# Feed-forward kernel: down products of a whole body in one run of 32 matmuls, and the stores and gathers reordered to suit

## What was changed

From the third body on, TensorE runs no down product in the first three tiles of a body. Behind the seventh gate product (the first one of the fourth tile) it runs all four of the body before, 32 matmuls in a row. In the last body the run stands behind the first gate product of the second tile and has three products; the fourth follows after the last up product. The third body also still has, in its first tile, the last down product of the first body. The run uses four PSUM buffers, two of them ones that the first body alone used. VectorE does the four scaled adds together in the fourth tile, and the four dequantizing factors of a body in one instruction instead of four. SyncE issues the gather of a tile only after the store of the next tile's blocks, with one semaphore for each of the two block buffers.

```diff
-        dequant = sb("dequant", [P, TILES + 1], F32)
+        dequant = sb("dequant", [P, TILES], F32)
+        end_dequant = sb("end_dequant", [P, TILES], F32)
...
-        blocks_stored = sem("blocks_stored")
+        blocks_stored = [sem(f"blocks_stored{n}") for n in range(2)]
...
-        ends_y = {(last_body, 0): y_ps[0], (last_body, 1): spare_ps, (last_body, 2): val_ps[0],
-                  (last_body, TILES - 1): val_ps[1]}
+        RUN_TILE, LAST_RUN_TILE = TILES - 1, 1
+        run_y = [y_ps[0], y_ps[1], setup_ps, spare_ps]
+        ends_y = [y_ps[0], y_ps[1], val_ps[0], val_ps[1]]
 
         def y_of(i, j):
-            return ends_y[i, j] if isinstance(i, int) and (i, j) in ends_y else y_ps[j % 2]
+
+            if static(i) == 0:
+                return y_ps[j % 2]
+            return ends_y[j] if static(i) == last_body else run_y[j]
...
+            def body(i, load, last, late_row=True):
+
+                store_blocks(i, 0, True)
+                if late_row:
+                    store_row((i - 1) * ROWS - 1)
+                store_blocks(i, 1, True)
+                gather_blocks(i, 0, True)
+                if not last:
+                    store_blocks(i, 2, True)
+                    if load:
                         load_rows(i + 2)
                         load_columns(i + 2)
-                    if not by_tensor:
-                        gather_blocks(i * TILES + j, j, not first)
+                gather_blocks(i, 1, True)
+                if not last:
+                    gather_blocks(i, 2, True)
+                    store_blocks(i, 3, True)
+                store_row((i - 1) * ROWS)
+                if not last:
+                    gather_blocks(i, 3, True)
...
-            def down_product(i, j, reused):
+            def down_product(i, j, results):
                 pe.wait_ge(turned[j], 16 * QUADS * (i + 1))
-                if reused:
-                    pe.wait_ge(y_done, i * TILES + j - 1)
+                if results is not None:
+                    pe.wait_ge(y_done, results)
...
-            def body(i, last, second=False):
+            def down_run(i, tiles):
+                for n in range(tiles):
+                    down_product(i, n, i * TILES if n == 0 else None)
+
+            def body(i, last, second=False, third=False):
                 for j in range(TILES):
...
                     gate_half(i, j, 0)
+                    if not second and not last and j == RUN_TILE:
+                        down_run(i - 1, TILES)
                     val_half(i, j, 0)
                     gate_half(i, j, 1)
 
                     if last and j == TILES - 1:
-                        down_product(*before(i - 1, j), True)
                         near_transposes()
                     elif second and j >= 1:
...
-                        down_product(i - 1, j - 1, j == TILES - 1)
-                    elif not second:
-                        down_product(*before(i - 1, j), True)
+                        down_product(i - 1, j - 1, 1 if j == TILES - 1 else None)
+                    elif third and j == 0:
+                        down_product(i - 2, TILES - 1, 2)
+                    elif last and j == LAST_RUN_TILE:
+                        down_run(i - 1, TILES - 1)
...
-            with pe.Fori(2, last_body) as i:
+            body(2, False, False, True)
+            with pe.Fori(3, last_body) as i:
                 body(i, False)
...
-            def row_results(j, column):
-
-                nc.vector.tensor_scalar(dequant[:, column:column + 1], rowmax[:, j:j + 1], down_factor[:, :],
+            def row_results(factors):
+
+                nc.vector.tensor_scalar(factors[:, :], rowmax[:, :], down_factor[:, :],
                                         None, ALU.mult).then_inc(dequant_ready, 1)
...
-            def body(i, last):
+            def body(i, last, third=False):
                 for j in range(TILES):
                     early_turn = last and j in (1, 2)
                     h_half(i, j, 0)
+                    if early_turn:
+                        turn_blocks(*before(i, j), True)
                     if j == 0:
+                        row_results(dequant)
                         scaled_parts(i, 1, True)
...
                         if not early_turn:
                             turn_blocks(*before(i, j), True)
-                        result(*before(i - 1, j))
-                        dve.wait_ge(y_done, i * TILES + j - TILES)
-                        row_results((j - 1) % TILES, (j - 1) % TILES)
+                        if third and j == 0:
+                            result(i - 2, TILES - 1)
+                        if j == (LAST_RUN_TILE if last else RUN_TILE):
+                            result(i - 1, 0)
+                            result(i - 1, 1)
+                            if not last:
+                                result(i - 1, 2)
+                                result(i - 1, 3)
+                        if last and j == LAST_RUN_TILE + 1:
+                            result(i - 1, 2)
```

More of the change, by code:

```diff
@@ L278, in store_blocks, with gather_blocks @@
                     wait_alone(sp, turned[j], 16 * QUADS * i, sp_passed)
-                sp.dma_start(block_rows[j], h_blocks[:, j % 2, :]).then_inc(blocks_stored, 16)
-            def gather_blocks(t, j, reused):
+                sp.dma_start(block_rows[j], h_blocks[:, j % 2, :]).then_inc(blocks_stored[j % 2], 16)
+            def gather_blocks(i, j, reused):
                 if reused:
-                    wait_alone(sp, y_ready, t - TILES + 1, sp_passed)
-                wait_alone(sp, blocks_stored, 16 * (t + 1), sp_passed)
+                    wait_alone(sp, y_ready, (i - 1) * TILES + j + 1, sp_passed)
+                wait_alone(sp, blocks_stored[j % 2], 16 * (i * (TILES // 2) + j // 2 + 1), sp_passed)
                 for q in range(QUADS):
@@ L290, in gather_blocks, with first_body @@
                         .then_inc(turned[j], 16)
-            def body(i, first, load, last, late_row=True):
-                for j in range(TILES):
-                    by_tensor = last and j >= TILES - 2
-                    if not by_tensor:
[L296 to L302, removed]
+            def first_body():
+                store_blocks(0, 0, False)
+                gather_blocks(0, 0, False)
+                store_blocks(0, 1, False)
+                load_rows(2)
+                load_columns(2)
+                gather_blocks(0, 1, False)
+                store_blocks(0, 2, False)
+                store_blocks(0, 3, False)
+                gather_blocks(0, 2, False)
+                gather_blocks(0, 3, False)
+            def body(i, load, last, late_row=True):
[7 more added lines that the diff above has]
+                    if load:
                         load_rows(i + 2)
                         load_columns(i + 2)
-                    if not by_tensor:
-                        gather_blocks(i * TILES + j, j, not first)
+                gather_blocks(i, 1, True)
[5 more added lines that the diff above has]
+                    gather_blocks(i, 3, True)
             for k in range(K):
@@ L320, in _ @@
             load_columns(1)
-            body(0, True, True, False, False)
-            body(1, False, True, False, False)
+            first_body()
+            body(1, True, False, False)
             with sp.Fori(2, bodies - 2) as i:
-                body(i, False, True, False)
-            body(bodies - 2, False, False, False)
-            body(bodies - 1, False, False, True)
+                body(i, True, False)
+            body(bodies - 2, False, False)
+            body(bodies - 1, False, True)
             store_row(batches - ROWS - 1)
@@ L469, in last_val_half @@
                 pe.wait_ge(h_ready, HALVES * (bodies * TILES - 1))
+                pe.wait_ge(y_done, last_body * TILES - 1)
                 for out, part in zip(last_val_ps, LAST_PARTS):
                     up_product(out, TILES - 1, 2 * c + 1, part, last_val_ready)
-            def down_product(i, j, reused):
+            def down_product(i, j, results):
                 pe.wait_ge(turned[j], 16 * QUADS * (i + 1))
-                if reused:
-                    pe.wait_ge(y_done, i * TILES + j - 1)
+                if results is not None:
+                    pe.wait_ge(y_done, results)
                 rows = h_q[:, j, :].rearrange("p (g t e) -> p e g t", g=QUADS, e=HALVES)
@@ L531, in _ @@
             body(1, False, True)
-            with pe.Fori(2, last_body) as i:
+            body(2, False, False, True)
+            with pe.Fori(3, last_body) as i:
                 body(i, False)
             body(last_body, True)
-            down_product(last_body - 1, TILES - 1, True)
-            down_product(last_body, 0, True)
+            down_product(last_body - 1, TILES - 1, None)
+            down_product(last_body, 0, None)
             low = low_half((TILES - 1) % 2)
@@ L551, in _ @@
                 mm.then_inc(last_turned[c], 1)
```

(31 more changed lines are left out.)

## What the kernel has to compute

```
# x: (16, 256, 256) f32, cond: (16, 64), norm_w: (256, 64), up_w: (2048, 256), down_w: (256, 1024)
scale = cond @ norm_w.T + 1.0
ms = mean(x * x, axis=-1, keepdims=True)
h = x * (scale[:, None, :] * rsqrt(ms + 1e-6))
val, gate = split(h @ up_w.T, 2, axis=-1)
h = val * gelu(gate)                    # exact gelu, 1024 columns
hq = round_clip(h * 127 / rowmax|h|) / (127 / rowmax|h|)        # a factor for each token
wq = clip(round(down_w / mean|down_w|), -1, 1) * mean|down_w|
y = hq @ wq.T + x
```

## The kernel as it stood

| | |
|---|---|
| Time, median of 3 runs | 217.46 us (217.35 to 219.53) |
| The profiled execution's own time | 216.64 us |
| Its span | 214.8 us |
| PE busy | 210.9 us (98%) |
| DVE busy | 184.8 us (86%) |
| ACT busy | 143.8 us (67%) |
| POOL busy | 24.1 us (11%) |
| Chain that ended last | PE 98% |
| Down matmuls, x232 | 30.2 us busy, 274 ns of one |
| Up matmuls of one kind (gate, hi x hi), x108 | 42.0 us busy, 389 ns of one |

### One profiled run, no edit

One profiled execution on the slowest core, in us unless ns is written; L12 is line 12 of the kernel. 1 busy time (PEld: TensorE's weight loads), 2 busy tenths in 40 slices (PEclk: granted clock), 3 DMA queues, 4 the chain that ended last, 5 costly groups with the idle time before them and its releaser, 6 DMA issues.

```text
span 214.8 us, 4258 instructions
## 1 busy us (share of the span) xinstructions
PE 210.9 (98%) x1064; PEld 170.2 (79%) x1064; DVE 184.8 (86%) x412; ACT 143.8 (67%) x208; POOL 24.1 (11%) x121
## 2 busy tenths in 40 slices
PE   7999999999999999999999999999999999999994
PEld 3888788888878888878888888888887888887884
DVE  2669999999899998999788997889789897998875
ACT  4376999998657967568557785469764685775421
POOL 1000231002300050002300041000500014000000
DMA  5994003854477457845784548525583353445345
GB/s 146 309 356 178 2 3 88 269 109 92 103 238 187 98 146 209 230 98 147 187 253 98 146 94 248 142 67 143 139 265 73 90 142 79 129 98 144 77 84 191
DMA packets 75196, 31.67 MB, mean 147 GB/s; under 512 B 64560, under 2 KB 65968, under 8 KB 75056
## 3 DMA queue, kind: packets, MB, share of 16 engines
q1 hardware_dynamic: 74752, 31.15, 53.8%
q10 hardware_dynamic: 432, 0.39, 0.6%
HBM read 19.47 MB, written 12.06 MB: 147 GB/s over the span
## 4 chain that ended last, share of the span: by engine, by line
PE 98%; DVE 0%; issue 0%
PE val_ps L453 34%; PE gate_ps L453 34%; PE y_ps L479 12%; PE gate_ps L401 4%; PE y_ps L401 3%; PE val_ps L401 3%; PE setup_ps L453 2%; PE spare_ps L453 1%; PE setup_ps L401 1%; PE spare_ps L401 1%; PE y_ps L394 1%; PE val_ps L557 0%; PE spare_ps L479 0%; PE val_ps L542 0%; PE y_ps L528 0%; PE spare_ps L528 0%
## 5 line engine op out<-in xcount | busy, mean ns | idle before, releaser
L575 ACT ACTIVATE gelu<-gate_ps,rs 128x512 f32<-128x512 f32 x58 | 39.0, 674 | 45.3 <-PE gate_ps L453 40.6
L773 DVE TENSOR_TENSOR h<-val_ps,gelu 128x512 f32<-128x512 f32 x57 | 39.2, 688 | 10.7 <-PE val_ps L453 7.9
L453 PE MATMUL val_ps<-up_hi,xs_hi 128*128 128x512 f32 (+1 forms) x108 | 44.1, 408 | 0.0
L453 PE MATMUL val_ps<-up_hi,xs_lo 128*128 128x512 f32 (+1 forms) x108 | 42.1, 390 | 0.0
L453 PE MATMUL val_ps<-up_lo,xs_hi 128*128 128x512 f32 (+1 forms) x108 | 42.0, 389 | 0.0
L453 PE MATMUL gate_ps<-up_hi,xs_hi 128*128 128x512 f32 x108 | 42.0, 389 | 0.0
L453 PE MATMUL gate_ps<-up_lo,xs_hi 128*128 128x512 f32 x108 | 42.0, 389 | 0.0
L453 PE MATMUL gate_ps<-up_hi,xs_lo 128*128 128x512 f32 x108 | 42.0, 389 | 0.0
L594 ACT ACTIVATE h_int<-h_round 128x1024 bf16<-128x1024 f32 x30 | 40.9, 1363 | 1.0
L584 ACT ACTIVATE h_round<-h,round_bias,quant 128x1024 f32<-128x1024 f32 x28 | 34.9, 1246 | 8.4 <-DVE quant L816 8.0
L830 DVE STREAM_TRANSPOSE h_blocks<-h_int 128x512 int32<-128x512 int32 x30 | 33.5, 1116 | 1.0 <-ACT h_int L594 0.6
(11 more groups left out here) (134 smaller groups left out, 236.5 us busy)
## 6 DMA issues: line engine op xcount, KB each, us to landing
block_rows<-h_blocks SPq DMA_DIRECT2D x30, 256.0 KB, 2.1
h_q<-block_rows SPq DMA_DIRECT2D x120, 64.0 KB, 2.6
x_sb<-x_rows SPq DMA_DIRECT2D x8, 512.0 KB, 3.8
xt_sb<-x_cols SPq DMA_DIRECT2D x7, 512.0 KB, 4.7
y_rows<-x_sb SPq DMA_DIRECT2D x14, 256.0 KB, 2.3
up_sb<-up_t SPq DMA_DIRECT2D x3, 512.0 KB, 8.1
down_sb<-down_t SPq DMA_DIRECT2D x1, 1024.0 KB, 6.8
y_rows<-x_sb SPq DMA_DIRECT2D x4, 128.0 KB, 1.8
```

Source lines behind the costliest of these rows:

```text
L453: mm = nc.tensor.matmul(out[:, 0:columns.stop - columns.start], x_part, up_part[:, n, k, columns], start=(m == 0), stop=(m == len(every) - 1))
L575: nc.scalar.activation(gelu[:, gelu_slot(i, j, c), :], pair(i, j, c)[0][:, :], ACT.Gelu, scale=rs[:, j:j + 1]).then_inc(gelu_ready, 1)
L773: nc.vector.tensor_tensor(rows[:, columns], pair(i, j, c)[1][:, :], gelu[:, gelu_slot(i, j, c), :], ALU.mult)\
```

## Forecast, written ahead of the run

The prediction took TensorE to bound the kernel where the change acts. Saving 16 turns between f32 and bf16 matmuls at 0.03 to 0.08 us gives 0.5 to 1.4 us, hence 216.6 us, range 215.4 to 217.9 us.

## On the chip

The kernel needs nearly the same time, 0.45% less.

| | before | changed |
|---|---|---|
| Time, median of 20 runs each | 217.86 us (217.12 to 219.53) | 216.96 us (216.04 to 217.94) |
| Ratio to before | | 0.9955, 95% interval 0.994 to 0.997 |
| The profiled execution's own time | 216.64 us | 216.69 us |
| Its span | 214.8 us | 214.9 us |
| PE busy | 210.9 us (98%) | 210.3 us (98%) |

By the ratio the change gains 0.98 us (0.45% of 217.86), 0.65 to 1.3 us by the interval; the two medians lie 0.90 us apart. So the two traces are compared over one stretch that holds every place from which the change takes a down product: from the first matmul of the first down product to the first matmul of the last val product.

A forecast was written before the change was run, and what follows sets the result against it.

The forecast's parts named there:

- The price of a turn: On TensorE, between f32 and bf16 matmuls: each place saved for a down product is worth 0.03 to 0.08 us.
- The count: Bodies three to eight: 24 places become 7; of 17 removed, transposes keep one; 16 x 0.03 to 0.08, 0.5 to 1.4 us.
- The rival: Six bodies: ScalarE and VectorE lag, TensorE waits some 0.7 us each for a buffer, 221 us; slower by over 1%: 0.10.
- the 0.86 us forecast: Whole kernel: a gain of under half a per cent, to an expected 216.6 us; chance 0.82 for within 1%.

## Review

### Why the prediction was right, and what it left out

**The main cause.** The change gains time because TensorE turns less often from bf16 matmuls back to f32 ones. Before, the 24 down products from the third body to the last up product stood each in a place of its own (one of them beside the transposes of the last body); now they stand in 7 places. A loop body fell from 25.44 to 25.30 us for three turns less, 0.047 us a turn. With the four products of a body dealt out to four places again, and all else as changed, the body took 25.46 us and the stretch from the first down product to the last val product 166.68 us, as before the change (166.67 us); with the run it took 166.09 to 166.46 us.

**The price of a turn.** The prediction set it at 0.03 to 0.08 us, from 0.91 us for a product in its own place and 0.83 to 0.88 us for one more in a run. Measured is 0.047 us, inside that, but neither term stood quite where it was put. In the changed kernel 86 f32 matmuls away from the run start 0.2266 us apart, so 24 of them take 5.44 us, and of the 6.36 us between two single products 0.92 us are the product's: the 0.91 us was 0.01 us low, because 0.227 us was taken 24 times. From the first matmul of the products to the second f32 matmul behind them it is 1.12 us with one product and 3.74 us with four, so one more costs 0.87 us: near the 0.88 us taken from the starts of matmuls, and not the 0.83 us from the starts of loads. 0.91 less 0.88 us alone would have given 0.03 us a turn; 0.92 less 0.87 us gives the measured 0.05 us. What the rows show at a turn: the first f32 matmul behind a bf16 one lasts 0.48 us instead of 0.39, and its weight load takes 0.188 us, while bf16 matmuls in a run start 0.110 us apart. The Trainium skill, TensorE: Matmul & The Clock Gate, section "Weight-path perf modes — Fast Weight Load (FWL) and DoubleRow", says that the fast weight load is off where the data is f32 and measures it at about twice the speed; the ratio of the loads here agrees, 98 ns for bf16 and 188 ns for f32, though no run shows that this is the reason. That the long load is what the turn pays for is not shown: no run changed it alone, and only some 0.02 us lie at the turn itself (1.12 us to the second f32 matmul, against 0.87 + 0.23 = 1.10 us), while another 0.02 us lie in the seven f32 matmuls behind it, which start 0.230 us apart.

**The count.** The prediction counted 17 places less and took one off for the transposes of the last body, so 16. At 0.047 us that is 0.75 us, inside the 0.5 to 1.4 us of its sum. Up to there the mechanism held.

**What it left out: two gathers that a run meets too early.** A run needs the gathered data of three or four tiles at one point, where single products had met theirs one by one. In the third body the fourth product of the run waited for its gather, and the run took 3.94 us to the second f32 matmul behind it, instead of the 3.74 us of the loop's runs: 0.20 us. The last part of that gather landed 3.6 us after its issue, those of the two runs behind it 2.8 and 1.9 us after theirs; why they differ stays open. In the last body, whose run stands two tiles earlier, the third product waited, for 0.06, 0.17 and 0.29 us in three traces of the changed kernel (2.92, 3.03 and 3.15 us against 2.86 us without the wait). The books then close: 0.75 - 0.20 - 0.06 = 0.49 us against 0.51 us measured in the first trace, from the first down product to the last val product; in the second the third body did not wait, 0.75 - 0.17 = 0.58 against 0.58; in the third, with 3.97 us in the third body, 0.75 - 0.23 - 0.29 = 0.23 against 0.21. So the new waits cost a quarter to two thirds of what the turns give.

**The rival did not come.** The prediction feared most that ScalarE and VectorE fall behind in the tiles without a down product and TensorE waits for a buffer, 221 us. They do fall behind: ScalarE waited 1.90 us for VectorE's factor and VectorE 0.90 us for a gelu, where before it was 0.81 and 0.20 us at most. But no matmul of the loop waited for either, and behind the run VectorE waited 1.10 us for TensorE, so the arrears were paid within the body.

**What was not a cause.** With the first body's factors in four instructions again the ratio was 0.9970, beside 0.9974 of the changed kernel: VectorE's saved 0.36 us there are not seen in the time. The new order of stores and gathers stayed in the kernel with four places, which was no faster than before (1.0004).

**What stays open.** The first timing gave 0.98 us (interval 0.65 to 1.3), two more 0.59 and 0.57 us (0.02 to 1.15 and 0.11 to 1.0), and the traces 0.21 to 0.58 us over the stretch. The traces show no part that would give the rest of the first figure. Behind the stretch they are alike (9.2 us to the end of the span in both traces of the kernel before, 9.2 to 9.3 us in three with the change); the start moves by 1 us from execution to execution (38.96 and 40.02 us to the first down product in two traces of the kernel before), and 0.4 us can hide in it. So it is in part luck that the first timing's 0.98 us lies so near the 0.86 us forecast: the turns are worth 0.75 us, the waits that the prediction put at nothing take a part of that, and the traces give at most 0.58 us. The time came out at 216.96 us and not at 216.6 us because the kernel before, with 20 runs, has its median at 217.86 us and not at the 217.46 us from which the forecast started.

### What to carry to other kernels

Where TensorE has no gaps, count the places in which it turns from short bf16 matmuls back to long f32 ones and price a turn by two starts: one product alone between the others, less one more product in a run; here 0.047 us, so 16 turns are worth 0.75 us in 217. That is a small difference of two large numbers, so take each over many matmuls: here 0.01 us in the 0.91 us was a fifth of the price. A run makes several transfers due at one point: look at when the last of them lands, above all in the passes beside the loop, where the run may stand earlier or the transfer land later. For a gain of half a per cent, compare a stretch between two events in the traces and not the spans: the stretch before repeated to 0.01 us while the start moved by 1 us.

### What was not expected of the hardware

A turn is cheaper where turns stand close: with the 32 matmuls of a run dealt out as 16 pairs between single f32 matmuls the body took 25.69 us instead of 25.30 us, 0.026 us for each of 15 turns, against 0.047 us with whole products. The rest seems to lie behind the turn. Before the change, the f32 matmuls behind a down product start 0.230 us apart for seven matmuls (110.05 to 111.66 us) and only then 0.227 us (112.11 to 115.29 us, 14 matmuls); 7 x 0.003 = 0.02 us, about the difference. With pairs no f32 matmul has another right behind it to be late. No run tests this by itself.

In a run, 16 matmuls of 256 columns took 1.76 us, 0.110 us each. The Trainium skill, TensorE: Matmul & The Clock Gate, section "Back-to-back issue gap", gives 262 cycles for 256 columns at full clock as the gap of a matmul that stands alone, an estimate of 0.109 us at 2.4 GHz; the trace agrees for a run too, with a granted clock of 1.0.
